# Four-layer graph network on one core: four-tile products in sweeps 1 and 2, turns as column tiles, more load slots at both ends, stores after the last load, last diagonal block earlier

## The chip, the cores and the metric

The kernel runs on one NeuronCore of a Trainium2 chip. The metric is device time in microseconds (us) of one execution, and the median of several runs is compared. The profile shows the engines of this core: TensorE (PE, its weight loads PEld), VectorE (DVE), ScalarE (ACT), GpSimd (POOL) and SyncE (SP), which here only issues loads.

## What is computed

`x` has 8192 rows of 64 features, `adj` is a dense 8192 x 8192 matrix in float32 (mostly zeros, but stored in full, 268 MB). Four layers follow each other, each on `h = relu(layernorm(x))`, each added to `x`:

```python
# layer 0: two hops
for k in range(2): h = tanh(concat([adj @ h, h], axis=1) @ W0[k])
x = x + h
# layer 1
Ax = adj @ h
x = x + 1.0 - 0.1 * h - 0.01 * sum(h * Ax, axis=1)
# layer 2: three hops with adj * adj, element by element
for W, b in ((W0, b0), (W1, b1), (W2, b2)): h = (adj * adj) @ h @ W.T + b
x = x + h
# layer 3: a = adj + I, d = (row sums of a) ** -0.5
x = x + (d[:, None] * a * d[None, :]) @ h @ W3
```

So `adj` (or its elementwise square, or `adj + I`) is multiplied seven times with 8192 x 64 vectors. Each of these products is called a sweep, 1 to 7.

## The kernel before

**Units.** `adj` is cut into 8 x 8 blocks of 1024 x 1024 and each block into four units (`NQ`) of 1 MB. A unit is 128 partitions by two rows of 1024 numbers. One product with a unit is four matmuls (eight instructions in the trace): the stationary operand is a vector tile of 128 x 64 from `vecs`, the moving one 512 columns of the unit, and two column tiles of the array (output partitions 0 to 63 and 64 to 127) work side by side. All of `adj` doesn't fit on the chip, so units are loaded again for each sweep.

**Sharing.** To load less, most units are used for two sweeps at once. Sweeps walk strip by strip (a strip is one block row); odd and even sweeps go in opposite directions (`strip_of`, line 34), so that while sweep k takes strip s, blocks whose vectors are already final for sweep k + 1 serve both. The kinds of units: `alone` (sweep 1 only), `shared` (two sweeps from one load, `shared`, line 583), `own` (the block on the diagonal of sweep 1), `diag` (the diagonal block for the next sweep; for the strips in `HELD` it reuses the `own` units that were kept in their slots), `early` (a kept `alone` block used a second time), `again` (in sweeps 3 and 6: the same slot, squared in place by ScalarE after its first use), `lower` (in the last part: sweep 7 only). Sweep 7 has no walk of its own: it is done by `diag` and `lower` blocks inside sweep 6.

**The order is written out by hand** in `first_sweep` (39), `between` (97), `middle_sweep` (131) and `last_sweeps` (153). Each engine's program calls the same functions with its own callbacks, so the engines agree. TensorE runs the units in this order, in one queue.

**The plan of the loads** (lines 258 to 268): going through the units in order, each load takes the slot that comes free first, by the number of the last unit that uses what lies in it. There are `SLOTS = 13` slots of 1 MB; the last one holds `row_sums` until the diagonal block of strip 4 in the step from sweep 2 to 3. SP issues the loads in order (417 to 433); before each it waits until TensorE has ended the last unit of the slot's former load and, where VectorE adds that load to the row sums, until it has.

**Row sums.** For layer 3 VectorE adds whole units in sweep 1 and the start of sweep 2 (`add_rows`, 907), folds the sum of a strip (`fold_rows`, 924) through `row_fold`, and later makes the inverse roots in `dtmp` (`inverse_roots`, 955).

**Posts.** When a strip's sum is complete it is multiplied by the layer's 64 x 64 weight on TensorE, two row tiles of 64 features packed in 128 partitions. `product` (681) does that in two column tiles with a 128 x 128 moving operand of which half is zeros; it is used in sweep 1 (`begin_post` for the `h` term, `post` for the sum) and for both terms of sweep 2. `quarters` (693) does it in four 64 x 64 tiles; it is used in sweeps 4 to 7. `product` writes one bank, `quarters` writes half of each of two banks, `post_ps` and `turn_ps`. ScalarE applies tanh in sweeps 1 and 2 (`post`, 513), VectorE does the rest (`post`, 805, `end_post`, 871). The vectors of the next sweep come out of that.

**Turns.** In sweeps 1 and 2 the second operand of the concatenation is also multiplied by a weight, so its tiles are transposed first: `turn` (660) makes four 128 x 128 transposes into `turn_ps`, and ScalarE copies them out (`copy_turned`, 474), in sweep 2 to `turned_sb`.

**The end.** In `last_sweeps`, strip 7's column is the last: `lower(0, 7)` to `lower(6, 7)`, each but the first followed by the post of sweep 7 of the strip before, then `diag(7, 7)`, whose units GpSimd first adds the identity to (435), then the last two posts. ScalarE's queue stores each strip's 256 KB as soon as its post is done (556 to 560).

## Time and profile before

| | us |
|---|---|
| median of 3 runs | 3209.7 |
| lowest and highest | 3209.17, 3210.84 |
| the profiled execution, its own time | 3208.44 |
| its span, first to last instruction | 3206.6 |
| TensorE busy with matmuls | 3161.4 (99%) |
| ScalarE, VectorE busy | 1118.7 (35%), 995.8 (31%) |
| loads of `adj` | 1100 of 1 MB; 362 GB/s over the span |
| mean granted clock of TensorE | 0.999 of full speed |

Matmuls overlap and their ends are modelled, so a busy TensorE is read by the distance between the starts of its groups, not by its busy time. A row of a timeline gives the start and the length of a group of instructions in us and, in brackets, the idle time of the engine ahead of it with what ended it.

### The profile page before, as it was taken

The page shows a single profiled execution, that of the slowest core. Times are in us where ns is not written, and L with a number is a line of the kernel's source. Part 1 is how long each engine was busy: PE and PEld are TensorE (multiplying, and loading weights), DVE is VectorE, ACT ScalarE, POOL GpSimd, SP SyncE. Part 2 cuts the span into 40 slices and gives each one's busy share as a digit, 9 for nine tenths or more (in the row PEclk, how much of TensorE's full clock was granted, in tenths as well). Part 3 has the DMA queues.
Part 4 walks back from the last instruction along what each step waited for, and adds up shares of the span by engine and source line. Part 5 has one row for each costly group of instructions (what it writes and reads, how often), then busy time and mean ns, then how long its engine had stood idle before and what let it go on. Part 6 is the DMA issues. An engine that isn't in the chain of part 4 may idle for free.

```text
span 3206.6 us, 36493 instructions
## 1 busy us (share of the span) xinstructions
PE 3161.4 (99%) x15970; PEld 1081.2 (34%) x15970; DVE 995.8 (31%) x1540; ACT 1118.7 (35%) x896; POOL 28.2 (1%) x68
## 2 busy tenths in 40 slices
PE   7999999999999999999999999999999999999998
PEld 2333333333333333333333333333333333333332
DVE  2237988772247765221110000000000231110112
ACT  6100000000000005556586665576655443333320
POOL 0000000000000000000000000000000000000000
PEclk9999999999999999999999999999999999999999
DMA  9999999889878899988899988899888999999998
GB/s 405 399 399 421 419 421 382 333 307 362 328 281 326 338 355 403 335 330 330 304 383 350 352 330 307 316 390 353 329 328 303 368 397 400 402 407 409 405 409 365
DMA packets 160863, 1160.78 MB, mean 362 GB/s; under 512 B 17856, under 2 KB 18368, under 8 KB 19776
## 3 DMA queue, kind: packets, MB, share of 16 engines
q1 hardware_dynamic: 158544, 1153.77, 92.2%
q10 hardware_dynamic: 2160, 4.69, 0.4%
q8 instruction: 125, 2.05, 0.2%
q14 instruction: 34, 0.28, 0.0%
HBM read 1156.28 MB, written 2.10 MB: 361 GB/s over the span
## 4 chain that ended last, share of the span: by engine, by line
PE 94%; DMA 3%; ACT 2%; DVE 1%; issue 0%; POOL 0%; POOLq 0%; ACTq 0%; DVEq 0%
PE shared_ps L608 72%; PE sum_ps L631 14%; PE shared_ps L631 7%; DMA slots<-adj_units 3%; PE post_ps L687 1%; ACT vecs L466 1%; PE post_ps L700 1%; ACT partial L466 0%; DMA resid<-x_rows 0%; ACT slots L466 0%; PE post_ps L670 0%; ACT row_fold L466 0%; PE post_ps L738 0%; ACT slots L554 0%; DVE small L773 0%
## 5 line engine op out<-in xcount | busy, mean ns | idle before, releaser
L608 PE MATMUL shared_ps<-slots,vecs 128*64 128x512 f32 x10720 | 2318.9, 592 | 1.2 <-ACT slots L554 0.7
L554 ACT ACTIVATE slots<-slots 128x2048 f32<-128x2048 f32 x544 | 1033.5, 1909 | 890.7 <-PE shared_ps L608 557.6
L608 PEld LDWEIGHTS shared_ps<-slots,vecs 128*64 128x64 f32 x10720 | 767.3, 137 | 1513.9 <-issue 1502.8
L921 DVE TENSOR_TENSOR slots<-slots 128x2048 f32<-128x2048 f32 x245 | 561.3, 2291 | 105.8 <-DMA slots<-adj_units 84.0
L631 PE MATMUL sum_ps<-slots,vecs 128*64 128x512 f32 x2144 | 472.7, 593 | 3.9 <-POOL slots L444 3.1
L631 PE MATMUL shared_ps<-slots,vecs 128*64 128x512 f32 x1472 | 332.3, 599 | 27.9 <-DMA slots<-adj_units 27.6
L899 DVE TENSOR_TENSOR sum_sb<-shared_ps,partial 128x512 f32<-128x512 f32 x35 | 24.2, 691 | 1048.5 <-PE shared_ps L608 1048.5
L631 PEld LDWEIGHTS sum_ps<-slots,vecs 128*64 128x64 f32 x2144 | 152.7, 137 | 304.3 <-issue 294.3
L890 DVE TENSOR_TENSOR partial<-sum_ps,partial 128x512 f32<-128x512 f32 x61 | 42.1, 691 | 641.3 <-PE sum_ps L631 489.3
L631 PEld LDWEIGHTS shared_ps<-slots,vecs 128*64 128x64 f32 x1472 | 103.1, 138 | 242.1 <-issue 186.5
L504 ACT ACTIVATE partial<-shared_ps 128x512 f32<-128x512 f32 x7 | 4.2, 599 | 427.7 <-PE shared_ps L608 427.7
L529 ACT ACTIVATE scratch<-post_ps 128x256 f32<-128x256 f32 x16 | 5.3, 381 | 407.0 <-PE post_ps L687 407.0
L444 POOL TENSOR_TENSOR slots<-slots,ident 128x128 f32<-128x128 f32 x64 | 28.0, 458 | 3169.4 <-DMA slots<-adj_units 3169.4
L510 ACT ACTIVATE sum_sb<-shared_ps 128x512 f32<-128x512 f32 x8 | 4.8, 599 | 138.1 <-PE shared_ps L631 138.1
L904 DVE COPY partial<-shared_ps 128x512 f32<-128x512 f32 x35 | 23.9, 682 | 27.3 <-PE shared_ps L608 27.3
L890 DVE TENSOR_TENSOR partial<-shared_ps,partial 128x512 f32<-128x512 f32 x10 | 6.9, 690 | 69.8 <-PE shared_ps L631 69.8
L773 DVE SCALAR_TENSOR_TENSOR small<-small 128x4 f32<-128x4 f32 (+1 forms) x159 | 26.1, 164 | 5.5
L874 DVE TENSOR_TENSOR partial<-post_ps,partial 128x512 f32<-128x512 f32 x8 | 5.5, 691 | 65.3 <-PE post_ps L687 65.3
L466 ACT ACTIVATE vecs<-resid,dinv,dtmp 128x64 f32<-128x64 f32 x56 | 19.3, 427 | 18.1 <-DVE dinv L982 18.1
L886 DVE COPY partial<-sum_ps 128x512 f32<-128x512 f32 x6 | 4.2, 692 | 69.0 <-PE sum_ps L631 69.0
L526 ACT ACTIVATE vecs<-partial 128x256 f32<-128x256 f32 x16 | 5.8, 409 | 54.8 <-DVE partial L874 54.8
L775 DVE SCALAR_TENSOR_TENSOR small<-small 128x4 f32<-128x4 f32 (+1 forms) x138 | 22.7, 164 | 4.7
(76 smaller groups left out, 501.2 us busy)
## 6 DMA issues: line engine op xcount, KB each, us to landing
slots<-adj_units SPq DMA_DIRECT2D x1100, 1024.0 KB, 7.9
out_rows<-resid ACTq DMA_DIRECT2D x8, 256.0 KB, 7.1
resid<-x_rows ACTq DMA_DIRECT2D x1, 1536.0 KB, 10.7
weights<-w_pairs ACTq DMA_DIRECT2D x1, 384.0 KB, 8.2
resid<-x_rows SPq DMA_DIRECT2D x1, 256.0 KB, 4.0
resid<-x_rows ACTq DMA_DIRECT2D x1, 256.0 KB, 4.5
weights<-w_pairs ACTq DMA_DIRECT2D x1, 128.0 KB, 8.1
bias_sb<-bias_rows ACTq DMA_DIRECT2D x1, 96.0 KB, 12.9
```

Of the source, the lines that this page charges most:

```text
L444: nc.gpsimd.tensor_tensor(slot[:, b, cols], slot[:, b, cols], ident[:, :], ALU.add).then_inc(eye_added, 1)
L466: last = nc.scalar.activation(to(t), resid[:, t, :], func, **col)
L554: nc.scalar.activation(slot, slot, ACT.Square).then_inc(squared, 1)
L608: last = nc.tensor.matmul(to[i * D:(i + 1) * D, g, :], vecs[:, (k - 1 + g) % 2, col * NT + 2 * q + b, :], slot[:, b, i * BANK:(i + 1) * BA ...
L631: last = nc.tensor.matmul(bank[i * D:(i + 1) * D, :], vecs[:, (k - 1) % 2, col * NT + 2 * q + b, :], slot[:, b, i * BANK:(i + 1) * BANK], ...
L687: last = nc.tensor.matmul(to[h * D:(h + 1) * D, t], rows[:, t * P + h * D:t * P + (h + 1) * D], weights[:, w, :], start=n == 0, stop=n == ...
L700: last = nc.tensor.matmul(post_banks[h * D:(h + 1) * D, i, t * D:(t + 1) * D], rows[part, t * P + h * D:t * P + (h + 1) * D], weights[part ...
L773: then(nc.vector.scalar_tensor_tensor(out=t, in0=t, scalar=-0.5, in1=v, op0=ALU.mult, op1=ALU.mult))
L890: nc.vector.tensor_tensor(to, bank, to, ALU.add).then_inc(folded, 1)
L899: nc.vector.tensor_tensor(sum_sb[:, :], shared_ps[s % 2][:, 0, :], partial[:, (k - 1) % 2, i, :], ALU.add).then_inc(sum_ready, 1)
L904: nc.vector.tensor_copy(partial[:, k % 2, strip(k, s), :], shared_ps[s % 2][:, 1, :]).then_inc(partial_kept, 1)
L921: nc.vector.tensor_tensor(row_sums[:, :, :], first, slot, ALU.add).then_inc(rows_added, 1)
```

## The change

1. **More slots.** `SLOTS` is 14. Three further slots lie in memory that is idle part of the time: two at the start (half of the later strips' kept sums in `partial`, and half of the vectors of odd sweeps in `vecs`), open to loads whose last use is ahead of strip 4 of sweep 1; and one at the end, `SPARE`, again in `partial`, from strip 4 of sweep 6 on, whose first load also waits for the post and the sum that read that memory last. To make room, `row_fold`, `turned_sb` and `dtmp` move into other tensors (row sums are folded in place).
2. **Order at the start.** In strip 1 the `diag` block comes ahead of the `shared` block; in strips 2 to 4 the `diag` block, and in strip 2 the `early` block, come right after the first `shared` block instead of after an `alone` block.
3. **Four-tile products.** `quarters` takes several terms; the posts of sweeps 1 and 2 use it. `begin_post` stays with `product`. ScalarE's tanh and VectorE's `end_post` read the two half banks.
4. **Turns.** `turn` makes eight plain products with the identity in two column tiles instead of four transposes. As the posts of sweep 2 now write `turn_ps` too, the turn waits for the tanh of the post ahead, and in sweep 2 it stands after the third unit of a strip instead of the first.
5. **The end.** `diag(7, 7)` is moved ahead of `lower(6, 7)`, and the post of strip 7 into the middle of that block; one post follows the last unit. ScalarE waits for the last load before it stores anything, then stores strips 0 to 4 of the walk in one DMA (1.25 MB), then the others one by one.

```diff
-SLOTS = 13
+SLOTS = 14
 def first_sweep
             block("alone", 1, T - 1, (1, 2, 3))
-            block("shared", 1, 0)
             rights, lefts = rights[1:], []
             block("diag", 0, 0)
+            block("shared", 1, 0)
         else:
...
             lefts = lefts[1:]
+            if s - 1 in HELD:
+                block("diag", s - 1, s - 1)
+            if s == 2:
+                block("early", 0, 1)
         for n in range(max(len(rights), len(lefts))):
             if n < len(rights):
                 block("alone", s, rights[n])
-            if n == 0 and s > 1 and s - 1 in HELD:
-                block("diag", s - 1, s - 1)
-                if s == 2:
-                    block("early", 0, 1)
 def middle_sweep
-                    if k == 2:
-                        turn(2, s)
+                if s > 1 and u == 0 and q == 2 and k == 2:
+                    turn(2, s)
 def last_sweeps
-    for r in range(1, T - 1):
+    for r in range(1, T - 2):
         block("lower", r, T - 1)
         post(7, r - 1)
     block("diag", T - 1, T - 1)
+    post(7, T - 3)
+    block("lower", T - 2, T - 1, (0, 1))
+    post(7, T - 1)
+    block("lower", T - 2, T - 1, (2, 3))
     post(7, T - 2)
-    post(7, T - 1)
 the plan of the loads
+    SPARE = SLOTS
+    free_at.append(done(("shared", 6, T // 2, 0, 0)))
+    LATE_STRIP = T // 2
+    EXTRA = (SLOTS + 1, SLOTS + 2)
+    free_at += [-SLOTS - 2, -SLOTS - 1]
     for key in loads:
-        slot_no[key] = c = free_at.index(min(free_at))
+        in_time = done(last_use[key]) <= unit_no["shared", 1, LATE_STRIP, 0, 0]
+        slot_no[key] = c = min((c for c in range(len(free_at)) if in_time or c not in EXTRA),
+                               key=lambda c: free_at[c])
 sync
+                elif slot_no[key] == SPARE:
+                    sp.wait_ge(post_done, strips_before(6, 0) + 1)
+                    sp.wait_ge(sum_ready, kept_before(6, T // 2 - 1) - (T - 1))
 scalar
-            for s in range(T):
-                tiles = slice(strip(7, s) * NT, (strip(7, s) + 1) * NT)
-                act.wait_ge(vec_ready, strips_before(SWEEPS + 1, s) + 1)
+            _, landed, count = slot_of(loads[-1])
+            act.wait_ge(landed, count)
+            parts = [(0, 5), (5, 6), (7, 8), (6, 7)]
+            for lo, hi in parts:
+                tiles = slice(strip(7, hi - 1) * NT, (strip(7, lo) + 1) * NT)
+                act.wait_ge(vec_ready, T + posts_before(7, hi - 1) + 1)
                 act.dma_start(out[:, tiles, :], resid[:, tiles, :]).then_inc(out_stored, 16)
 tensor: turn
+                if k == 2:
+                    upto(post_ended, T)
+                    upto(tanh_ready, 2 * s)
                 for t in range(NT // 2):
-                    pair = vecs[:, (k - 1) % 2, i * NT + 2 * t:i * NT + 2 * t + 2, :]
-                    last = nc.tensor.transpose(turn_ps[:, t * P:(t + 1) * P],
-                                               pair.rearrange("p c d -> p (c d)"), ident[:, :])
+                    for c in range(2):
+                        last = nc.tensor.matmul(turn_ps[c * D:(c + 1) * D, t * P:(t + 1) * P],
+                                                vecs[:, (k - 1) % 2, i * NT + 2 * t + c, :],
+                                                ident[:, :], start=True, stop=True,
+                                                skip_group_check=True)
 tensor: quarters, post
                 for t in range(NT // 2):
-                    for h in range(2):
+                    for n, (rows, w) in enumerate(terms):
+                        for h in range(2):
...
-                    product([(src, WEIGHTS[1])]).then_inc(post_done, 1)
+                    upto(turn_copied, T)
+                    quarters([(src, WEIGHTS[1])]).then_inc(post_done, 1)
...
-                    last = product([(src, WEIGHTS[2]), (turned_sb[:, :], SECOND[2])])
+                    last = quarters([(src, WEIGHTS[2]), (turned_sb, SECOND[2])])
```

## Rows read from the trace of the kernel before

**Rows 1.** The page: span, one group of instructions, one DMA issue.

```profile
span 3206.6 us, 36493 instructions
...
L529 ACT ACTIVATE scratch<-post_ps 128x256 f32<-128x256 f32 x16 | 5.3, 381 | 407.0 <-PE post_ps L687 407.0
...
resid<-x_rows ACTq DMA_DIRECT2D x1, 1536.0 KB, 10.7
```

**Rows 2.** Timeline of TensorE (start, length, instructions), a post of sweep 1.

```profile
261.58 7.04 PE L608 MATMUL shared_ps<-slots,vecs 128*64 128x512 f32 x32
268.45 1.04 PE L687 MATMUL post_ps<-weights,sum_sb 128*64 128x128 f32 x16
269.32 7.04 PE L608 MATMUL shared_ps<-slots,vecs 128*64 128x512 f32 x32
```

**Rows 3.** Who waited for whom: us in total, times, longest.

```profile
DVE scratch L847 <- ACT scratch L529: 28.1, 6, 10.4
PE shared_ps L631 <- DMA slots<-adj_units: 27.6, 29, 11.2
```

**Rows 4.** Timeline of TensorE, strips 1 and 2 of sweep 1.

```profile
142.09 1.94 PE L631 MATMUL shared_ps<-slots,vecs 128*64 128x512 f32 x8 [0.54 <-DMA slots<-adj_units]
...
176.86 7.09 PE L608 MATMUL shared_ps<-slots,vecs 128*64 128x512 f32 x32 [0.55 <-DMA slots<-adj_units]
...
198.01 1.94 PE L631 MATMUL shared_ps<-slots,vecs 128*64 128x512 f32 x8 [0.52 <-DMA slots<-adj_units]
...
213.51 13.90 PE L608 MATMUL shared_ps<-slots,vecs 128*64 128x512 f32 x64
```

**Rows 5.** Timeline of all engines, the end.

```profile
3144.97 59.58 ACTq L559 DMA_DIRECT2D out_rows<-resid  x8
...
3158.66 5.53 PE L631 MATMUL sum_ps<-slots,vecs 128*64 128x512 f32 x24
...
3191.39 0.87 POOL L444 TENSOR_TENSOR slots<-slots,ident 128x128 f32<-128x128 f32 x2 [1.62 <-DMA slots<-adj_units]
...
3196.89 0.87 POOL L444 TENSOR_TENSOR slots<-slots,ident 128x128 f32<-128x128 f32 x2 [2.18 <-DMA slots<-adj_units]
...
3197.81 1.94 PE L631 MATMUL sum_ps<-slots,vecs 128*64 128x512 f32 x8 [1.10 <-POOL slots L444]
...
3199.85 0.69 DVE L890 TENSOR_TENSOR partial<-sum_ps,partial 128x512 f32<-128x512 f32 x1 [9.51 <-PE sum_ps L631]
...
3203.49 0.69 DVE L822 TENSOR_TENSOR resid<-resid,scratch 128x512 f32<-128x512 f32 x1
```

**Rows 6.** Timeline of VectorE, row sums of strip 0.

```profile
85.23 2.29 DVE L921 TENSOR_TENSOR slots<-slots 128x2048 f32<-128x2048 f32 x1 [4.29 <-DMA slots<-adj_units]
...
90.45 2.29 DVE L921 TENSOR_TENSOR slots<-slots 128x2048 f32<-128x2048 f32 x1 [0.46 <-DMA slots<-adj_units]
```

**Rows 7.** Whom SP's load queue waited for, first 250 us.

```profile
SPq L429 <- DVE slots L921: 31.2, 9, 15.9
```

**Rows 8.** Timeline of TensorE, two posts of sweep 7 and a block.

```profile
3143.37 7.09 PE L631 MATMUL shared_ps<-slots,vecs 128*64 128x512 f32 x32
3150.39 0.69 PE L700 MATMUL post_ps<-weights,partial 64*64 64x64 f32 x32
3151.01 5.37 PE L631 MATMUL sum_ps<-slots,vecs 128*64 128x512 f32 x24
```

**Rows 9.** Instructions grouped by line: busy us, mean ns.

```profile
L700 PE MATMUL post_ps<-weights,sum_sb 64*64 64x64 f32 x672 | 14.6, 224 | 0.0
```

**Rows 10.** Timeline of TensorE, first post and turn of sweep 2.

```profile
748.23 0.39 PE L687 MATMUL post_ps<-weights,partial 128*64 128x128 f32 x4
...
749.97 7.04 PE L631 MATMUL sum_ps<-slots,vecs 128*64 128x512 f32 x32
...
770.67 0.66 PE L670 MATMUL post_ps<-ident,vecs 128*128 128x128 f32 x4
771.26 3.65 PE L608 MATMUL shared_ps<-slots,vecs 128*64 128x512 f32 x16
```

More of the change, by code:

```diff
@@ L303, in strips_before, with posts_before @@
         return T * (k - 1) + s
+    def posts_before(k, s):
+        return T * (k - 1) + ({T - 2: T - 1, T - 1: T - 2}.get(s, s) if k == 7 else s)
     def turns_before(k, s):
@@ L396, in slot_of @@
             c = slot_no[key]
-            return slots[:, c], slot_landed[c], landing[key]
+            slot = others[c - SLOTS] if c >= SLOTS else slots[:, c]
+            return slot, slot_landed[c], landing[key]
         rows_at = {}
@@ L503, in keep @@
                 act.wait_ge(unit_done, block_done("shared", 1, s, s - 1))
+                if s == LATE_STRIP:
+                    act.wait_ge(rows_added, max(rows_at[key] for key in rows_at
+                                                if key in slot_no and slot_no[key] in EXTRA))
                 nc.scalar.activation(partial[:, 1, s, :], shared_ps[s % 2][:, 1, :],
@@ L691, in product, with quarters @@
                 return last
-            def quarters(rows, w):
+            def quarters(terms):
                 for t in range(NT // 2):
-                    for h in range(2):
-                        for i in range(2):
-                            part = slice(i * D, (i + 1) * D)
-                            last = nc.tensor.matmul(
-                                post_banks[h * D:(h + 1) * D, i, t * D:(t + 1) * D],
-                                rows[part, t * P + h * D:t * P + (h + 1) * D], weights[part, w, part],
-                                start=True, stop=True, skip_group_check=True)
+                    for n, (rows, w) in enumerate(terms):
+                        for h in range(2):
+                            for i in range(2):
+                                part = slice(i * D, (i + 1) * D)
+                                last = nc.tensor.matmul(
+                                    post_banks[h * D:(h + 1) * D, i, t * D:(t + 1) * D],
+                                    rows[part, t * P + h * D:t * P + (h + 1) * D],
+                                    weights[part, w, part], start=n == 0,
+                                    stop=n == len(terms) - 1, skip_group_check=True)
                 return last
@@ L840, in update @@
                 z_all = z
-                if k == 3:
-                    z = z[:, half]
-                else:
-                    z = z[:, half.start // 2:half.stop // 2]
+                z = z[:, half] if k == 3 else z[:, half.start // 2:half.stop // 2]
                 if k == 2:
@@ L1060, in _ @@
             fold("diag", 6, T - 1, T - 1)
+            post(7, T - 3)
+            post(7, T - 1)
+            fold("lower", 6, T - 2, T - 1)
             post(7, T - 2)
-            post(7, T - 1)
 def kernel(x, adj, L0_gnn_W, L1_gnn_t, L2_gnn_W0, L2_gnn_b0, L2_gnn_W1, L2_gnn_b1, L2_gnn_W2,
```

67 lines of the change are left out of this document (34 added, 33 removed).

## The prediction

> **What bounds the kernel now.** I read the page first, then whom TensorE waited for, then its timeline at both ends, then single posts between them. The span is 3206.6 us [rows 1]. TensorE is the bound almost everywhere: four units (a unit is one 1 MB piece of the matrix used by one product) take 6.87 us, 1.717 each, as 261.58 to 268.45 shows [rows 2]; there are 7 x 256 = 1792 of them, 3077 us. So only three things can bring time: TensorE's waits, the small products between the units (posts and turns), and the tail. The longest waits are 27.6 us, for pieces of the matrix [rows 3]. The reader should see that they lie in two places. At the start, 14 units from 142.09 on begin one every 2.484 us until 176.86 [rows 4], so 1 MB lands every 2.484 us (422 GB/s) against 1.717 us of work: 14 x 0.767 = 10.7 us of waits. At the end, the last sixteen units begin between 3158.66 and 3197.81 [rows 5]: 39.15 us for 15 unit times (25.75) and three posts (2.3, priced below), so 11.1 us of waits. In between, the loads are ahead.
>
> **The start.** The loads form a line of 2.484 us each as long as their queue is fed. VectorE's row sum at 85.23 waited for load 29 (counted from 0), that at 90.45 for load 31 [rows 6]. An unbroken line puts load 64 at 85.23 + 35 x 2.484 = 172.2, or 90.45 + 33 x 2.484 = 172.4. Its unit, the first of strip 2, began at 176.86 [rows 4]. So the line was broken for 4.5 us: eight of the twelve usable slots were held (the own block of strip 0 until its second use, the early block until strip 2), and the loads from 36 on had to wait for units or row sums. The change gives 15 slots up to strip 4 (13 of the array, two in memory not yet used) and uses the own block again four units earlier. I followed its load plan: load 39 waits for unit 32, load 43 for the first diagonal unit, load 47 for the first shared one, load 55 for unit 48; with today's times of these units each is free 12 to 17 us ahead of its place in the unbroken line, where two places (5 us) keep the queue fed. So load 64 comes 4.5 us earlier. Of the 10.7 us of waits, 6.2 remain, and in them hide the eight turns of sweep 1 and its first post. Then, from 176.86 to 213.51, TensorE had 13.74 + 0.87 + 6.87 + 13.74 = 35.2 us of work but took 36.65; one of these waits is seen at 198.01 [rows 4]. With the diagonal and the early block put ahead of the alone block, its loads have 13.7 us more: 1.4 us gained. Start: **-5.9 us**. Bounds: -2.5 (the row sums keep the added slots for most of the break) and -7.5 (the rate of later loads, untouched by waits, is a little better).
> The moved diagonal blocks have a thinner cover. They need the tanh of the post just ahead; 13.74 us of units stood between, now 6.87. The chain to hide is an add like the fold, 0.69 [rows 5], and two tanh of 0.38 [rows 1], under 2.5 us with hand-offs: no wait. Were VectorE late by more than 4 us, each of three places would pay the rest.
>
> **Posts of sweep 1.** A one-term product in two column tiles costs 269.32 - 268.45 = 0.87 us [rows 2]. In four tiles, as sweeps 4 to 7 have it, a block and its post take 3151.01 - 3143.37 = 7.64, less 6.87: 0.77 [rows 8]. So 0.10 is gained, times the seven posts behind 176.86: **-0.7 us**, bounds 0 and -1.
>
> **Posts and turns of sweep 2.** Two terms in two tiles take 749.97 - 748.23 = 1.74 us [rows 10]. No row shows two terms in four tiles. The lower end is 0.77 plus 32 more instructions at the pace of the first 32: these take 0.69 us [rows 8], of which the last 0.22 [rows 9], so 0.47 for 31: 1.24, or a little less if the array is fed better, 1.20. The upper end is twice the single one, 1.54. I take 1.23, since the tiles are changed once for both terms: -0.51 each.
> The turn goes the other way. It begins at 770.67 and units follow at 771.26, 0.59 [rows 10]; the change of tiles around it costs 0.15 more, as around the post in [rows 8], where a block takes 7.02 (3143.37 to 3150.39) instead of the 6.87 of [rows 2]: 0.74. As column tiles it is eight products of 64 weights and 128 moving columns, the shape of the 0.87: +0.13 each. The other bound is no change.
> Eight strips: 8 x (-0.51 + 0.13) = **-3.0 us**; bounds 8 x (-0.20 + 0.13) = -0.6 and 8 x (-0.54) = -4.3.
> On the turn a page can be weighed against these rows. The Trainium skill, "TensorEngine Tiling (Array Packing)", section Key Properties, says that changing the tiling mode drains the engine; by that alone the column-tiled turn would save the 0.15 around it and the sum would be 2.2 us better. The same page's Restrictions exclude the transpose mode for FP32 under column tiling, so the turn must become plain products; the trace's 0.87 for that shape against 0.74 decides, and the turn is dearer.
> The turn is put two units later because posts now write its bank: it waits for the tanh of the post ahead. Two units of 3.43 us (two products each) cover that. Behind the turn on TensorE's queue stand all further units.
>
> **The end.** There are 15 slots instead of 13 (one more in the array, one in half of the kept sums from strip 4 of sweep 6 on). By the plan, each load near the end waits for the unit for which the load two places earlier waited, so load n lands when n - 2 did. The last load but two landed at 3191.39, the last at 3196.89 (GpSimd waited for each) [rows 5]. By 3191 five stores of 256 KB had gone in between, one per post from 3144.97 on [rows 5], 0.62 us each at 422 GB/s: 3.1 us. The change holds all stores until the last load has landed. So the last load lands at 3191.4 - 3.1 = 3188.3 (clock of before, all that is ahead unshifted). TensorE alone, with four posts ahead of the last unit, would begin it at 3158.66 + 25.75 + 3.1 = 3187.5. The loads still decide, by 0.8 us. The last unit passes GpSimd no more, since the diagonal block is moved up. It begins at 3188.3 instead of 3197.81: -9.5.
> The tail: the fold begins 2.04 us after that unit (3197.81 to 3199.85) and takes 0.69; then the post with its hand-offs 0.9, VectorE's two steps 1.4, and the store 2.4 (from 3203.49 + 0.69 to the span's end) [rows 1, 5]: 3188.3 + 2.04 + 5.4 = 3195.7 against 3206.6. Before, two posts stood there. End: **-10.9 us**, 1.4 of it the tail.
> Bounds: TensorE alone, -11.7. On the other side, the other seven strips' stores, 1.8 MB, now start at 3188.3. At 422 GB/s they take 4.4 us and end ahead of the last store's issue at 3193.3. No row shows such a store; the 1.5 MB load of x took 10.7 us beside others [rows 1], by which the end would come some 5 us later: -5.9. I take the line's speed, since nothing else moves by then.
> At nothing: row folds in place and reused scratch (same engine, same order); one load that waits for a sum of strip 3 in sweep 6 and holds SP's queue for some 4 us, with 13 filled slots (22 us of work) ahead; ScalarE's wait for the last load, behind which only stores stand.
>
> **Sum.** -5.9 - 0.7 - 3.0 - 10.9 = -20.5 us. The profiled execution took 3208.44 us for its span of 3206.6; that span becomes 3186.1. The median shown is 3209.7, 1.3 above that execution, so I predict 3189.2.
>
> **Rivals.**
> Held start: row sums of 2.29 us [rows 6] free slots in VectorE's order; if they keep the added ones, the line stays broken: +3.4, 3192.6. For it: SP waited 31.2 us for them in the first 250 us [rows 7]. Against: the sums concerned end near 113, and their slots' next loads are due from 130 on. Chance 0.10.
> Stores exposed: what lies behind the last load is slower than the line, +2.5 to 5: 3191.7 to 3194.2. For it: the load of x. Against: the queues are otherwise empty. Chance 0.17.
> The tiles bring nothing (the change doesn't do what it says): two terms at 1.54 and turns at 0.87 or more: +2.5 to 3.5, 3192. Chance 0.09.
> Slower: in sweep 2 each of seven turns now stands behind a tanh, which stands behind the residual that VectorE keeps among its row sums. A tanh that ends within 6.87 us of its post costs nothing; from 9.8 us on (2.9 us of stall, 7 times) it eats the whole gain. The longest wait between these engines there is 10.4 us, VectorE for the tanh [rows 3]; if ScalarE waited that long for VectorE, the stall would be 10.4 + 1.2 for the tanh pair - 6.87 = 4.7, 7 times 33 us: 3222. Against it: the idle time ahead of the tanh, 407.0 us, is all put down to TensorE's posts [rows 1]. Chance 0.02.
> The forecast, 3189.2, has 0.62.
>
> **Range.** The strong bounds together, 7.5 + 1 + 4.3 + 11.7 = 24.5, give 3185.2. The end alone at its weak bound gives 3194.2, start and tiles together at theirs 3189.2 + 3.4 + 2.4 + 0.7 = 3195.7. I state 3185 to 3196. A difference under 0.2%, 6.4 us, can't be told from none. Faster 0.96, same 0.02, slower 0.02.
>
> **What would show it.** Start: the first unit of strip 2 near 172.4 and no wait for loads behind it; units still 2.484 us apart ahead of it. Sweep 2's posts near 1.23, its turns 0.87, no wait ahead of a turn. End: about 1 us of waits for loads, not 11, and one fold, post and store behind the last unit. Wrong would be: gaps ahead of turns, a wait for tanh at a diagonal block of strips 2 to 4, or a span that ends with a long store.

## The result and the profile after

The changed kernel takes 3189.61 us (median of 6, 3188.31 to 3191.91) against 3209.43 for the kernel before (median of 6): a ratio of 0.9938, 95% interval 0.9925 to 0.9951. Timed once more, beside other kernels, it took 3190.17 (median of 5, 3187.57 to 3190.93) against 3209.88: 0.9938, interval 0.9926 to 0.9951. The prediction was 3189.2, with 3185 to 3196 as the range. The total is right; its parts are taken one by one here, since two of them missed by over 1 us in the profiled execution. One execution, of e1 below, took 5307.75 us at a mean granted clock of 0.59; no median here includes it.

That execution took 3191.91 us, the longest of the six. The page's span and its line of TensorE:

```profile
span 3190.1 us, 37641 instructions
PE 3155.1 (99%) x16546; PEld 1081.8 (34%) x16546; DVE 996.2 (31%) x1540; ACT 1118.7 (35%) x896; POOL 28.3 (1%) x68
```

The span fell by 16.5 us [rows 1]. Where it fell is read from the starts of the same units in both traces. First the start, TensorE's timeline around strip 2 of sweep 1 (start, length, instructions, and in brackets the idle time ahead):

```profile
11.90 2.83 PE L665 MATMUL shared_ps<-partial,vecs 128*64 128x512 f32 x6 [11.90 <-DMA partial<-adj_units]
...
170.41 1.94 PE L665 MATMUL shared_ps<-slots,vecs 128*64 128x512 f32 x8 [0.55 <-DMA slots<-adj_units]
172.89 7.09 PE L642 MATMUL shared_ps<-slots,vecs 128*64 128x512 f32 x32 [0.54 <-DMA slots<-adj_units]
179.91 0.69 PE L741 MATMUL post_ps<-weights,sum_sb 64*64 64x64 f32 x32
180.53 3.65 PE L642 MATMUL shared_ps<-slots,vecs 128*64 128x512 f32 x16
...
208.05 7.04 PE L642 MATMUL shared_ps<-slots,vecs 128*64 128x512 f32 x32
```

The first unit of strip 2 answers to 176.86 in [rows 4], that at 208.05 to 213.51. Between the two, no row has a wait.

The waits (in total, times, longest) of TensorE, VectorE and SP's queue, SP's in the first 250 us:

```profile
PE shared_ps L665 <- DMA partial<-adj_units: 13.0, 3, 11.9
PE shared_ps L665 <- DMA slots<-adj_units: 7.2, 13, 0.7
...
PE shared_ps L665 <- DMA vecs<-adj_units: 0.6, 1, 0.6
...
DVE scratch L881 <- ACT scratch L559: 24.4, 6, 9.8
...
SPq L454 <- DVE slots L955: 23.0, 4, 15.8
```

Of the 27.6 us of waits for pieces of the matrix [rows 3], 11.9 of the first line (the first piece) and 8.9 of others are left; pieces now land in `partial` and `vecs` too.

The small products, TensorE's timeline in sweep 1 and then in sweep 2:

```profile
256.11 7.04 PE L642 MATMUL shared_ps<-slots,vecs 128*64 128x512 f32 x32
263.08 0.69 PE L741 MATMUL post_ps<-weights,sum_sb 64*64 64x64 f32 x32
263.71 3.65 PE L642 MATMUL shared_ps<-vecs 128*64 128x512 f32 x16
...
912.24 0.34 PE L741 MATMUL post_ps<-weights,sum_sb 64*64 64x64 f32 x8
912.40 0.30 PE L741 MATMUL post_ps<-weights,partial 64*64 64x64 f32 x8
...
913.33 7.09 PE L642 MATMUL shared_ps<-slots,vecs 128*64 128x512 f32 x32
920.25 1.04 PE L707 MATMUL post_ps<-ident,vecs 128*64 128x128 f32 x16
921.12 3.60 PE L642 MATMUL shared_ps<-slots,vecs 128*64 128x512 f32 x16
```

And the end, the timeline of all engines, with the page's lines on the stores (KB each, us from issue to landing) and, ahead of them, its line on a DMA queue that it calls `instruction` (packets, MB, share of 16 engines), which is needed further down:

```profile
3149.66 7.09 PE L665 MATMUL sum_ps<-slots,vecs 128*64 128x512 f32 x32
...
3180.99 5.36 ACTq L593 DMA_DIRECT2D out_rows<-resid  x4
...
3181.02 1.94 PE L665 MATMUL sum_ps<-slots,vecs 128*64 128x512 f32 x8 [0.29 <-DMA slots<-adj_units]
...
3183.06 0.69 DVE L924 TENSOR_TENSOR partial<-sum_ps,partial 128x512 f32<-128x512 f32 x1 [2.71 <-PE sum_ps L665]
...
3183.80 0.69 PE L741 MATMUL post_ps<-weights,partial 64*64 64x64 f32 x32 [0.85 <-DVE partial L924]
...
3185.29 0.69 DVE L859 TENSOR_TENSOR resid<-resid,scratch 128x512 f32<-128x512 f32 x1
```

```profile
q8 instruction: 130, 2.13, 0.3%
...
out_rows<-resid ACTq DMA_DIRECT2D x1, 1280.0 KB, 5.1
out_rows<-resid ACTq DMA_DIRECT2D x3, 256.0 KB, 5.3
```

These rows answer to [rows 5]: the block of the last four units ahead of the end started at 3158.66 and starts at 3149.66; the last unit started at 3197.81 and starts at 3181.02; one fold, one post and one pair of VectorE steps are left behind it. VectorE ends at 3185.98, and the span 4.1 us later, for a store that took 2.4 before.

Set beside the steps of the prediction, in the two profiled executions:

| stretch | before to after, us | measured | predicted |
|---|---|---|---|
| to strip 2's first unit | 176.86 to 172.89 | -4.0 | -4.5 |
| from there to the next shared block | 36.65 to 35.16 | -1.5 | -1.4 |
| from there to the last-four block | 2945.15 to 2941.61 | -3.5 | -3.7 |
| from there to the last unit | 39.15 to 31.36 | -7.8 | -9.5 |
| from there to the span's end | 8.79 to 9.08 | +0.3 | -1.4 |

### The profile page after: what moved, and what is told of

The parts are those of the page before. It is cut to its first block, busy times and chain, and to the rows that moved or that the text cites. A ratio compares the mean times of both kernels' runs of the same rounds, so it can differ in the third digit from the quotient of the medians.

```text
span 3190.1 us, 37641 instructions
## 1 busy us (share of the span) xinstructions
PE 3155.1 (99%) x16546; PEld 1081.8 (34%) x16546; DVE 996.2 (31%) x1540; ACT 1118.7 (35%) x896; POOL 28.3 (1%) x68
## 4 chain that ended last, share of the span: by engine, by line
PE 96%; DMA 2%; ACT 2%; DVE 0%; issue 0%; ACTq 0%; DVEq 0%
PE shared_ps L642 72%; PE sum_ps L665 14%; PE shared_ps L665 8%; DMA slots<-adj_units 2%; ACT vecs L494 1%; PE post_ps L741 1%; ACT partial L494 0%; DMA resid<-x_rows 0%; PE post_ps L707 0%; PE post_ps L781 0%; PE post_ps L727 0%; ACT slots L585 0%; DVE small L811 0%; DVE small L812 0%; DVE scratch L814 0%
## 5 line engine op out<-in xcount | busy, mean ns | idle before, releaser
L642 PE MATMUL shared_ps<-slots,vecs 128*64 128x512 f32 x10608 | 2297.1, 592 | 1.2 <-ACT slots L585 0.7
L642 PEld LDWEIGHTS shared_ps<-slots,vecs 128*64 128x64 f32 x10608 | 758.8, 137 | 1494.6 <-issue 1484.1
L955 DVE TENSOR_TENSOR slots<-slots 128x2048 f32<-128x2048 f32 x237 | 543.1, 2291 | 104.3 <-DMA slots<-adj_units 82.8
L665 PE MATMUL sum_ps<-slots,vecs 128*64 128x512 f32 x2064 | 455.9, 593 | 0.3 <-DMA slots<-adj_units 0.3
L665 PE MATMUL shared_ps<-slots,vecs 128*64 128x512 f32 x1328 | 297.7, 596 | 8.7 <-DMA slots<-adj_units 7.2
L665 PEld LDWEIGHTS shared_ps<-slots,vecs 128*64 128x64 f32 x1328 | 96.0, 137 | 197.0 <-issue 172.0
L507 ACT ACTIVATE partial<-post_ps 128x512 f32<-128x512 f32 x16 | 9.4, 589 | 83.7 <-PE post_ps L707 83.7
L665 PE MATMUL shared_ps<-partial,vecs 128*64 128x512 f32 x80 | 20.8, 643 | 13.0 <-DMA partial<-adj_units 13.0
L741 PEld LDWEIGHTS post_ps<-weights,sum_sb 64*64 64x64 f32 x1152 | 22.1, 134 | 29.2 <-issue 29.2
L812 DVE SCALAR_TENSOR_TENSOR small<-small 128x4 f32<-128x4 f32 (+1 forms) x159 | 25.9, 163 | 5.5
L741 PE MATMUL post_ps<-weights,sum_sb 64*64 64x64 f32 x1152 | 27.5, 224 | 0.0
```

Source lines behind the costliest of these rows:

```text
L507: nc.scalar.activation(to, turn_ps, ACT.Copy).then_inc(turn_copied, 1)
L642: last = nc.tensor.matmul(to[i * D:(i + 1) * D, g, :], vecs[:, (k - 1 + g) % 2, col * NT + 2 * q + b, :], slot[:, b, i * BANK:(i + 1) * BA ...
L665: last = nc.tensor.matmul(bank[i * D:(i + 1) * D, :], vecs[:, (k - 1) % 2, col * NT + 2 * q + b, :], slot[:, b, i * BANK:(i + 1) * BANK], ...
L741: last = nc.tensor.matmul(post_banks[h * D:(h + 1) * D, i, t * D:(t + 1) * D], rows[part, t * P + h * D:t * P + (h + 1) * D], weights[part ...
L812: then(nc.vector.scalar_tensor_tensor(out=t, in0=t, scalar=-0.5, in1=v, op0=ALU.mult, op1=ALU.mult))
L955: nc.vector.tensor_tensor(row_sums[:, :, :], first, slot, ALU.add).then_inc(rows_added, 1)
```

## Experiments

The theory under test: the start gains because the load line is no longer broken, the posts and turns by their prices, and the end because loads come two slots earlier and no store stands among them. Each kernel is the changed one with the edit shown; lines that only follow from an edit (who reads which bank, waits, the order of folds and of the last two stores in e7) are left out. The table holds what is compared below: the start of strip 2's first unit, of the last-four block and of the last unit, VectorE's end and the span's end, from each kernel's own profiled execution. The last two columns are read further down: the length of the last store (span less VectorE's end), and the start of the last packet of 16 KB in the queue `instruction`, from the trace's packet records. The eleven executions of the changed kernel spread over 4.3 us, so a difference of 1 us between two medians says little; differences are given against both of its timings.

| kernel | median, us | strip 2 | last-four block | last unit | VectorE ends | span | last store | code packet |
|---|---|---|---|---|---|---|---|---|
| changed, first | 3189.61 | 172.89 | 3149.66 | 3181.02 | 3185.98 | 3190.1 | 4.1 | 3182.15 |
| changed, again | 3190.17 | 172.62 | 3149.39 | 3180.38 | 3185.34 | 3189.1 | 3.7 | 3181.35 |
| e1 no start slots | 3190.47 | 172.68 | 3149.46 | 3179.59 | 3184.56 | 3188.7 | 4.1 | 3180.73 |
| e2 old start order | 3188.96 | 172.47 | 3149.23 | 3179.06 | 3184.03 | 3186.5 | 2.5 | 3177.74 |
| e3 transposes | 3187.17 | 172.48 | 3148.16 | 3177.75 | 3182.71 | 3185.2 | 2.5 | 3174.25 |
| e4 two-tile posts | 3193.74 | 172.68 | 3154.17 | 3184.34 | 3189.31 | 3192.8 | 3.5 | 3185.45 |
| e5 stores by strip | 3191.89 | 172.70 | 3149.48 | 3182.80 | 3187.76 | 3190.2 | 2.5 | 3183.88 |
| e6 no end slot | 3192.19 | 172.74 | 3149.51 | 3181.81 | 3186.78 | 3190.5 | 3.7 | 3184.53 |
| e7 diagonal last | 3190.75 | 172.55 | 3149.33 | 3179.48 | 3185.85 | 3189.0 | 3.1 | 3184.69 |
| e8 store on SP | 3189.63 | 172.59 | 3149.37 | 3179.22 | 3184.19 | 3186.9 | 2.7 | 3177.78 |
| e9 neither at the start | 3192.06 | 176.39 | 3153.17 | 3183.46 | 3188.43 | 3190.9 | 2.5 | 3181.70 |
| e10 stores earlier | 3193.88 | 172.64 | 3149.42 | 3183.97 | 3190.54 | 3193.0 | 2.5 | 3185.02 |
| e11 both e3 and e10 | 3191.86 | 172.59 | 3148.29 | 3181.11 | 3187.60 | 3190.1 | 2.5 | 3174.81 |

**The start: slots or order.** The first kernel takes the two slots in unused memory away, the second puts the old order of the diagonal and early blocks back.

```diff
-        in_time = done(last_use[key]) <= unit_no["shared", 1, LATE_STRIP, 0, 0]
+        in_time = False
```

> The changed kernel without its two extra slots at the start (13 of the array remain, 12 before the change); order of the blocks as changed. Theory (the line of loads was broken for want of free slots, and the changed order alone, with one more slot, frees the own block early enough): by the plan load 37 waits for unit 32, load 45 for the first shared unit, load 48 for the last one, each some 7 to 10 us ahead of its place in the line, so the line stays whole: first unit of strip 2 at 172.9 to 174 us as in the changed kernel (172.89), the total within 1 us of it. Rival (the added slots carry the gain at the start): strip 2 begins at 176 to 177 as before the change, total +3 to +4.5 us.

Median 3190.5 (three runs), ratio 0.9940 (0.9921 to 0.9960). Strip 2 starts at 172.68.

```diff
+            block("shared", 1, 0)
             block("diag", 0, 0)
-            block("shared", 1, 0)
...
-            if s - 1 in HELD:
-                block("diag", s - 1, s - 1)
-            if s == 2:
-                block("early", 0, 1)
...
+            if n == 0 and s > 1 and s - 1 in HELD:
+                block("diag", s - 1, s - 1)
+                if s == 2:
+                    block("early", 0, 1)
```

> The changed kernel with the diagonal and early blocks of strips 1 to 4 back in their old places; all slots as changed. Theory (slots and order are two cures of one wait): by the plan the first load that waits for the own block of strip 0 is load 47, at some 119 us for a place in the line at 130, so strip 2 still begins at 172.9 to 174, and the first shared block behind the early block still near 208: total within 1 us of the changed kernel. Rival (the order carries the gain): strip 2 begins at 176 to 177, and waits of 1.4 us come back behind it: total +4 to +5.5 us.

3188.96, ratio 0.9939 (0.9924 to 0.9954). Strip 2 starts at 172.47, again without waits behind it. So each of the two edits is enough alone. That leaves open whether either is needed beside the slot that the array gained. With both edits at once:

> Both cures of the start are taken out: no slots in unused memory before strip 4, and the diagonal and early blocks back in their old places. What stays of it is the one slot more in the array. Theory A (the break of the load line was short, and one slot more mends most of it too): strip 2's first unit starts at 172.9 to 174.5, total 3190 to 3191.5. Theory B (the two cures stand in for each other, and without both the line breaks as before): strip 2's first unit at 176 to 177, waits for loads up to 213, total 3194 to 3196.

3192.06, ratio 0.9945 (0.9931 to 0.9958), on one chip with the second timing of the changed kernel, 1.9 us above it. Its TensorE timeline:

```profile
174.07 1.94 PE L662 MATMUL shared_ps<-slots,vecs 128*64 128x512 f32 x8 [1.25 <-DMA slots<-adj_units]
176.39 7.09 PE L639 MATMUL shared_ps<-slots,vecs 128*64 128x512 f32 x32 [0.38 <-DMA slots<-adj_units]
183.41 0.69 PE L738 MATMUL post_ps<-weights,sum_sb 64*64 64x64 f32 x32
...
211.55 4.03 PE L639 MATMUL shared_ps<-slots,vecs 128*64 128x512 f32 x18
```

The line breaks as before (176.39 against 176.86): theory B on that point. But from 176.39 to 211.55 it takes 35.16 us, as the changed kernel does, where the kernel before took 36.65. So neither the two slots nor the order is needed for the 1.5 us behind strip 2: 0.1 of it is the four-tile post, and by elimination the rest is the slot in the array, which no run takes away alone. Either the slots or the order brings the other 3.8 (176.39 to 172.62). Theory B's total of 3194 to 3196 was too high by 2: of the 3.8 us lost at the start, 1.9 are seen in the median. In the profiles the other half came back at the end: 0.7 up to the last unit (30.29 us behind the last-four block against 30.99) and 1.3 in the tail (7.44 against 8.72). Both change from one execution to the next, as shown below, so the 1.9 says little of what the start is worth.

**Posts and turns.** The posts of sweeps 1 and 2 in two tiles again, and the turns as transposes again:

```diff
-                    quarters([(src, WEIGHTS[1])]).then_inc(post_done, 1)
+                    product([(src, WEIGHTS[1])]).then_inc(post_done, 1)
...
-                    last = quarters([(src, WEIGHTS[2]), (turned_sb, SECOND[2])])
+                    last = product([(src, WEIGHTS[2]), (turned_sb, SECOND[2])])
```

> The changed kernel with the posts of sweeps 1 and 2 back as products in two column tiles. Theory: 1.74 instead of 1.24 us for each of the eight posts of sweep 2 and 0.87 instead of 0.77 for the seven of sweep 1 that lie behind the waits for loads: the last block row begins 4.7 us later and the total is +4.7 us, unless the waits for loads at the end shrink by as much as 1.6 us, which is what they are in the changed kernel (then +3.1). Rival (the posts hide under other work): total within 1 us.

3193.74, ratio 0.9954 (0.9939 to 0.9969). From strip 2 to the last-four block 2981.49 us, against 2976.77 in both profiles of the changed kernel: +4.7.

```diff
-                    for c in range(2):
-                        last = nc.tensor.matmul(turn_ps[c * D:(c + 1) * D, t * P:(t + 1) * P],
-                                                vecs[:, (k - 1) % 2, i * NT + 2 * t + c, :],
-                                                ident[:, :], start=True, stop=True,
-                                                skip_group_check=True)
+                    pair = vecs[:, (k - 1) % 2, i * NT + 2 * t:i * NT + 2 * t + 2, :]
+                    last = nc.tensor.transpose(turn_ps[:, t * P:(t + 1) * P],
+                                               pair.rearrange("p c d -> p (c d)"), ident[:, :])
```

> The changed kernel with its 16 turns back as four transposes each, at their new places. Theory of the prediction (a column-tiled turn costs 0.87 us, as measured in the changed kernel, a transposed one 0.74 with its two changes of tiles): a turn of sweep 2 takes 0.74 from block to block, eight of them give 1.0 us; the turns of sweep 1 lie in front of units that wait for loads and give nothing: total -1 us. Rival (the drain at a change of tiles is dearer than the rows say): a turn of 0.9 us or more, total the same or up to 2 us longer.

3187.17 (3186.98 to 3188.10), ratio 0.9934 (0.9919 to 0.9949): the lowest time of all. The same turn in its TensorE timeline, and its last unit:

```profile
912.24 7.09 PE L642 MATMUL shared_ps<-slots,vecs 128*64 128x512 f32 x32
919.26 0.66 PE L707 MATMUL post_ps<-ident,vecs 128*128 128x128 f32 x4
919.85 3.65 PE L642 MATMUL shared_ps<-slots,vecs 128*64 128x512 f32 x16
...
3177.75 1.94 PE L665 MATMUL sum_ps<-slots,vecs 128*64 128x512 f32 x8 [0.32 <-DMA slots<-adj_units]
```

From strip 2 to the last-four block 2975.68 us, 1.09 less than the changed kernel: eight turns at 0.136. So this part of the change is a loss of about 1 us, and the kernel is better without it. The medians differ by 2.4 and 3.0. The rest lies behind the last-four block: there the profile is 1.4 to 1.8 us shorter up to the last unit and 1.2 to 1.6 in the last store, and that the transposes have a part in it is not shown.

**The end: who holds the last load.** Stores as they become ready (in strip order of the posts, not held), no added slot, and the diagonal block last again:

```diff
-            _, landed, count = slot_of(loads[-1])
-            act.wait_ge(landed, count)
-            parts = [(0, 5), (5, 6), (7, 8), (6, 7)]
+            parts = [(s, s + 1) for s in (0, 1, 2, 3, 4, 5, 7, 6)]
```

> The changed kernel with each strip stored as soon as its post is done, not behind the last load. Theory (a store of 256 KB ahead of the last load costs 0.62 us of the line of loads): five or six stores come ahead, so the last load lands 3.1 to 3.7 us later (last unit some 8 us instead of 4.8 us behind its place without waits), but the last store goes out alone and lands in 2.4 us as before the change instead of 4.1: total +1.4 to +2 us. Rival (held stores are worth the full 3.1): +3 us or more. Rival (the hold brings nothing, since the engines that are free early would take the stores): 0 or less.

3191.89, ratio 0.9944 (0.9927 to 0.9960): +2.3 and +1.7 in the median. The last unit starts 33.32 us after the last-four block, 2.0 and 2.3 later than in the changed kernel's two profiles (31.36 and 30.99) and 3.0 to 3.7 later than in the six others with the same end (29.59 to 30.29, listed further down), where 3.1 to 3.7 was expected. The last store takes 2.5 again, so part of the loss comes back behind the last load.

```diff
-        slot_no[key] = c = min((c for c in range(len(free_at)) if in_time or c not in EXTRA),
+        slot_no[key] = c = min((c for c in range(len(free_at)) if (in_time or c not in EXTRA) and c != SPARE),
```

> The changed kernel without the fifteenth slot at the end (14 remain). Theory (each slot shifts the line of loads by one place near the end): the last load lands 2.5 us later against TensorE, the waits for loads in the last three blocks grow by 2.5 us and the total by 2.5. Rival (TensorE, not the loads, sets the end in the changed kernel): below +1 us.

3192.19, ratio 0.9945 (0.9930 to 0.9960): +2.6 and +2.0, about one place in the load line, as expected. The last unit starts 32.30 us after the last-four block, 0.9 and 1.3 later than in the changed kernel's two profiles and 2.0 to 2.7 later than in the six others.

```diff
-    for r in range(1, T - 2):
+    for r in range(1, T - 1):
         block("lower", r, T - 1)
         post(7, r - 1)
     block("diag", T - 1, T - 1)
-    post(7, T - 3)
-    block("lower", T - 2, T - 1, (0, 1))
-    post(7, T - 1)
-    block("lower", T - 2, T - 1, (2, 3))
     post(7, T - 2)
+    post(7, T - 1)
```

> The changed kernel with the last diagonal block back at the end and two posts behind it; stores held behind the last load as changed. Theory (the move saves the addition of the identity by GpSimd behind the last load, 0.9 us, and one post, 1.4 us): the fold of the last block 0.9 us later, and 1.4 us more behind it, less what the last store waits for the others now (1.7 us): total +0.9 to +2.3 us. Rival (the last store waits for the held stores whatever stands ahead of it): total within 0.9 us.

3190.75, ratio 0.9941 (0.9926 to 0.9955): +1.1 and +0.6, so the rival, within 0.9, isn't excluded by the total. The last unit starts 30.15 us after the last-four block, no later than elsewhere, so the 0.9 us of the identity isn't seen there. The two posts behind it are: VectorE ends 6.37 us after its start instead of 4.96, the 1.4 us of the theory, and the tail is 9.52.

**The last store.** It took 4.1 us in the changed kernel. Its place in ScalarE's queue behind three others, or the DMA engines that they fill?

```diff
+            tiles = slice(strip(7, 6) * NT, (strip(7, 6) + 1) * NT)
+            sp.wait_ge(vec_ready, T + posts_before(7, 6) + 1)
+            sp.dma_start(out[:, tiles, :], resid[:, tiles, :]).then_inc(out_stored, 16)
...
-            parts = [(0, 5), (5, 6), (7, 8), (6, 7)]
+            parts = [(0, 5), (5, 6), (7, 8)]
```

> The changed kernel with only the last 256 KB stored from SP's queue instead of ScalarE's. In the changed kernel this store lands 3.75 us after its issue ended, before the change 2.4. Theory A (it stands behind the other stores in one queue): on another queue it lands in 2.4 to 3 us, total -0.7 to -1.3 us. Theory B (all stores together take the DMA engines until then): total the same within 0.5 us.

3189.63, ratio 0.9937 (0.9922 to 0.9952): no gain in the median, which speaks against the queue. The store took 2.7 us in this profile, but over all kernels that hold the stores behind the last load, in one queue, it is 2.5 to 4.1 as well, so the profile settles nothing; and it is 2.5 in e5 and 2.4 in the kernel before, where the others are long through. Suspected next were the bytes of the held stores (what else goes with the long ones stands below under the tail). So the next kernel lets them go three loads earlier:

```diff
-            _, landed, count = slot_of(loads[-1])
+            _, landed, count = slot_of(loads[-4])
```

> The four held stores wait for the landing of the last load but three instead of the last one; the rest as in the changed kernel. Theory A (the 16 DMA engines do not end the last loads together, so that the ones that are done early can take the 1.8 MB of held stores for nothing, and the last store then finds empty queues): last unit not later than in the changed kernel, last store 2.4 us, total 1 to 1.7 us less. Theory B (the stores take turns with the last three loads on every engine): the last load lands up to 2.9 us later, total 1 to 3 us more. Nothing else moves.

3193.88, ratio 0.9951 (0.9938 to 0.9963), 3.7 above the changed kernel beside it, where theory B had 1 to 3. The same edit on the kernel with transposes:

> The turns of the kernel before (transposes of two tiles at once, 0.74 us with the changes around them) in the changed kernel, and the stores let go three loads earlier. By the turns alone 1.1 us less than the changed kernel (they measured 1.09 from strip 2 to the last-four block). With theory A on the stores a further 1 to 1.7 us less: about 3187; with theory B 1 to 3 us more: 3190 to 3192.

3191.86, ratio 0.9945 (0.9931 to 0.9958). Theory B's side in both. In e10, TensorE's timeline at the end and the windows (busy time of each engine, granted clock, DMA share, GB/s):

```profile
3183.97 3.11 PE L665 MATMUL sum_ps<-slots,vecs 128*64 128x512 f32 x8 [2.66 <-DMA slots<-adj_units]
...
3187.92 1.13 PE L741 MATMUL post_ps<-weights,partial 64*64 64x64 f32 x32 [0.84 <-DVE partial L924]
```

```profile
3180.00:3182.00 2.00, 1.31 (x8) 0.14 (x2) 0.00 (x0) 0.00 (x0) 0.00 (x0) 1.00 0.65 256
3182.00:3184.00 2.00, 0.03 (x2) 0.03 (x2) 0.00 (x0) 0.00 (x0) 0.00 (x0) 1.00 0.18 69
3184.00:3187.00 3.00, 3.00 (x8) 0.55 (x8) 0.00 (x0) 0.00 (x0) 0.00 (x0) 0.60 0.04 10
3187.00:3189.00 2.00, 1.16 (x34) 0.94 (x32) 0.69 (x1) 0.00 (x0) 0.00 (x0) 0.50 0.00 0
```

The last unit starts 3.6 us later than beside it (3183.97 against 3180.38). TensorE waited 2.66 us ahead of it, and its granted clock fell from 1.00 to 0.50, that is from 2.4 to 1.2 GHz: the unit took 3.11 us and the post 1.13, instead of 1.94 and 0.69, 1.6 us together on the chain, which theory B had not foreseen. The store did take 2.5 again, 1.3 less. 3.6 + 1.6 - 1.3 = 3.9, the difference of the spans. So holding the stores behind the last load is better than either way of letting them go (e5, e10, e11). A hold between the two wasn't tried.

## Why the prediction held, point by point

**Start: right in size, and the cause was one of two.** Strip 2 came 4.0 us earlier instead of 4.5, but the first piece landed 0.67 later in this execution (11.90 against 11.23); counted from there it is 4.6 (4.1 in the second profile, whose first piece landed at 11.12). Units ahead of it are still 2.48 us apart. What the prediction had not seen is that slots and order are two cures for one break: it counted the slots and the earlier second use of the own block together for the line, and the order alone for the 1.4 us behind strip 2. The runs show that slots or order are enough for the line (e1, e2, e9). The 1.4 us was right in size by luck: with the old order it came all the same (35.15 us in e2, 35.16 in e9), so its step, the order gives the loads room, was wrong, and the slot in the array is what is left.

**Rival "held start": not seen.** SP's waits for row sums in the first 250 us fell from 31.2 [rows 7] to 23.0, and the line is whole. No wait of TensorE for a tanh stands at the moved diagonal blocks.

**Posts of sweep 1: right.** A block and its post take 7.60 us (256.11 to 263.71) or 7.64 (172.89 to 180.53); less the 6.87 of the block that is 0.73 to 0.77, where 0.87 stood in [rows 2] and 0.77 was put. In e4 the posts of both sweeps together cost 4.7 us (predicted 0.7 + 8 x 0.51 = 4.8).

**Posts and turns of sweep 2: right.** A two-term post takes 913.33 - 912.24 = 1.09, and a block ahead of four tiles 7.02 (172.89 to 179.91) instead of 6.87: 1.24 against 1.23. The turn takes 0.87, as costed from the shape of [rows 2], and e3 shows 0.136 a turn where +0.13 stood. A change of tiles costs 0.15 us around a transpose too: in e3 the block ahead of it takes 7.02 us (912.24 to 919.26). The Trainium skill says that a change of tiling mode drains the engine ("TensorEngine Tiling (Array Packing)", Key Properties); the trace agrees with it by these 0.15 us. But the plain products cost more than the transposes and this change together, so avoiding it was no gain. No turn waits for a tanh; the slower case, whose wait is now 9.8 at the longest, did not come.

**End: the mechanism right, two terms missed in this kernel's own profiles.** The last load comes at its new place (e6: with one slot less the last unit comes 2.0 to 2.7 us later than in six profiles, a place being 2.5), stores among loads cost (e5), and a second post behind the last unit costs 1.4 us there (e7), though in the total that stays within the spread. The last unit was put at 29.64 us after the last-four block. The changed kernel was profiled a second time for this:

> The changed kernel as it is, beside the three others on one chip, since differences of 1 to 2 us are asked of them. Expected: 3189.6 us, as in its six runs so far. Theory A (the profiled execution seen so far was a slow one of its kind: the last load landed 1.7 us later and the last store took 1.7 us longer than in its siblings): in this profile the last unit of the matrix starts 29.6 to 30.2 us after the last-four block ahead of the end, the span ends 7.4 to 8.5 us after that, and the span is 3186 to 3188. Theory B (the late end belongs to this kernel, and the siblings differ by their edits): 31 us or more and 9 us, with a span near 3190.

It lies between the theories, nearer to B: 30.99, 8.72 and a span of 3189.1. In the six other profiles with the same end it is 29.59 (e3), 29.83 (e2), 29.85 (e8), 30.13 (e1), 30.17 (e4) and 30.29 (e9), but 31.36 and 30.99 in the changed kernel's own: beside 25.75 us of units and 3.1 of posts these are 2.5 and 2.1 us of waits where the prediction had 0.8, and 0.7 to 1.4 in the six. Part of the second profile's delay arose 80 us earlier. These are its windows, and then those of e8 (columns as above):

```profile
3098.00:3100.00 2.00, 2.00 (x14) 0.58 (x9) 0.00 (x0) 0.00 (x0) 0.69 (x2) 1.00 1.03 336
3100.00:3102.00 2.00, 2.00 (x12) 0.71 (x10) 0.00 (x0) 0.00 (x0) 0.00 (x0) 1.00 0.88 274
3102.00:3104.00 2.00, 2.00 (x12) 0.72 (x10) 0.30 (x1) 0.00 (x0) 0.00 (x0) 1.00 0.86 320
```

```profile
3098.00:3100.00 2.00, 2.00 (x12) 0.60 (x10) 0.00 (x0) 0.00 (x0) 0.46 (x2) 1.00 1.03 401
3100.00:3102.00 2.00, 2.00 (x12) 0.69 (x10) 0.00 (x0) 0.00 (x0) 0.41 (x1) 1.00 0.99 397
3102.00:3104.00 2.00, 2.00 (x12) 0.72 (x10) 0.32 (x1) 0.00 (x0) 0.00 (x0) 1.00 1.01 426
```

The six microseconds moved 2 x (65 + 123 + 106) = 588 KB less in the first, 1.4 us at 422 GB/s, and its last unit starts 1.2 later. From 3110 to 3160 both move 417 to 424 GB/s. What opens this gap stays open.

In the first profile the same windows move 352, 365 and 377 GB/s, a smaller shortfall, and the delay is larger: its cause is another. Each load leaves sixteen landing marks in the trace, as many as there are DMA engines. Of the last load the first mark comes 26.84 us after the last-four block (26.96 in e8), but the last mark 31.31 (29.81 in e8): only a part of the load is late. That part fell back at the load that ended at 3156.19, 4.04 us after the one ahead instead of 2.48, while its other fifteen marks kept the pace; and it stayed back to the end. Just ahead, from 3152.65 for 1.11 us, stands a 16 KB packet of the queue `instruction`, by its name the program's own code. In the second profile the last mark falls back by 1.7 us in the same way at 3115.94, behind such a packet at 3113.80. Some six of these packets stand in the last 100 us of a profile, and most leave no such step (e8 has one too, of 1.5 us at 3092.18, from a smaller lag). That a packet delays the end when it meets the DMA engine that is last already fits these rows, but no run tests it.

**Tail: 9.08 and 8.72 instead of 7.44, the size of the rival "stores exposed" but not its cause.** Up to the end of VectorE all is as costed, 4.96 us from the last unit against 5.04. The last store then took 4.1 and 3.7 us instead of 2.4, and the prediction's own sign of being wrong, a span that ends with a long store, came. One step of it was mis-sized: it gave the held stores the line's 422 GB/s, so that they ended 4.4 us after the last load and ahead of the last store's issue. In e2, e3 and e9 they land 5.9 us after the last load, 0.8 behind that issue. But there the last store takes 2.5 us all the same, so their bytes alone don't lengthen it. What does go with the long stores stands in the last columns of the table. Ten profiles hold the stores behind the last load. In six of them a 16 KB packet of code starts between the last unit and VectorE's end, while the held stores move, and the last store takes 3.1 to 4.1 us. In the other four (e2, e3, e8, e9) the packet lies ahead of the last unit, and it takes 2.5 to 2.7. In the changed kernel's first profile thirteen of the last store's sixteen marks come by 3188.02, and the other three at 3188.47, 3189.08 and 3189.70. So the term that the prediction lacked is, as far as the traces show, a fetch of code among the stores: a coincidence in time without an exception, but no run moved the packet.

**The total is right, with luck in it.** The forecast added the 1.3 us by which the median of the kernel before lay above its profiled execution. In the changed kernel the profiled executions lie 2.3 and 0.8 us above their medians, as the longest of each set (3191.91 and 3190.93, among eleven from 3187.57 to 3191.91), so much of the two misses, 3.4 and 2.6 us together, can belong to these executions alone; what the others did isn't shown. Against the kernel before beside it, the gain is 19.8 and 19.7 us where 20.5 was predicted.

## What to carry to other kernels

Count two cures for one wait as one: undo each alone, and both, before either is credited. Stores held behind the last load cost the last store 0.1 to 1.7 us here; let go earlier they cost the loads 2.0 to 3.7 us (e5, e10), so hold them. When one execution ends later than its siblings, see what else used the DMA engines there before the change is blamed. An operation changed only to keep a tiling mode must cost less than the one that it replaces and the change of mode together.

## What was not expected of the hardware

The 16 DMA engines don't end a load together. In the changed kernel's first profile the last load's sixteen marks run from 3176.50 to 3180.97, and each of the ten loads ahead spreads as far, 4.5 us. So at the end the rate in windows of 1 us falls well ahead of the last landing (columns as above):

```profile
3175.00:3176.00 1.00, 1.00 (x8) 0.29 (x4) 0.96 (x2) 0.00 (x0) 0.00 (x0) 1.00 1.00 418
3176.00:3177.00 1.00, 1.00 (x8) 0.43 (x6) 0.15 (x1) 0.00 (x0) 0.00 (x0) 1.00 0.65 270
3177.00:3178.00 1.00, 1.00 (x6) 0.14 (x2) 0.00 (x0) 0.00 (x0) 0.00 (x0) 1.00 0.29 123
...
3180.00:3181.00 1.00, 0.73 (x4) 0.00 (x0) 0.35 (x1) 0.00 (x0) 0.00 (x0) 1.00 0.02 8
```

For some 4 us most engines have nothing to do, and the last unit waits for the few that are late. That idle time could not be had for the stores in e10: let go three loads earlier, they pushed the last landing back by 3.6 us. Ten of the last load's marks come no later than in the changed kernel's second profile (the tenth at 3177.86 against 3177.87); the other six are the late ones.

The other surprise is the clock. In e10 it fell to 0.50 behind the wait of 2.66 us and stayed there to the end of the work. In e11 it fell behind a wait of 2.36 and rose again: the last unit took 3.48 us, the post 0.69. In e5 a wait of 0.88 ahead of the last unit left it at 1.00.

```profile
3181.11 3.48 PE L665 MATMUL sum_ps<-slots,vecs 128*64 128x512 f32 x8 [2.36 <-DMA slots<-adj_units]
...
3185.43 0.69 PE L739 MATMUL post_ps<-weights,partial 64*64 64x64 f32 x32 [0.84 <-DVE partial L922]
```
